# Moving the value products of the second self attention from its first heads into its key and query stage

### Which function is being tuned?

```python
x_n = x / jnp.maximum(norm, 1e-12) * DIM ** 0.5 * gamma
qkv = (x_n @ w_qkv).reshape(b, n, HEADS + 2 * KV_HEADS, DIM_HEAD)
q, k, v = ...                                    # 16 query heads, 4 key heads, 4 value heads
q = q * cos + _rotate_half(q) * sin
k = k * cos + _rotate_half(k) * sin
k, v = jnp.tile(k, (1, 1, GQA, 1)), jnp.tile(v, (1, 1, GQA, 1))
sim = jnp.einsum('bihd,bjhd->bhij', q * DIM_HEAD ** (-0.5), k)
attn = jax.nn.softmax(jnp.where(causal_mask, -jnp.finfo(sim.dtype).max, sim), axis=-1)
out = jnp.einsum('bhij,bjhd->bihd', attn, v).reshape(b, n, DIM_INNER) @ w_out
```

### What does the change do?

The two products of values are issued in the front stage: the first after the stack of keys 0, the second after the keys of tile 3. Their copies on ScalarE follow the key copies 0 and 1, each now with a wait for the scale of its rows. The stacks use PSUM banks 0, 1, 4 and 5 in place of 0, 1, 6 and 7, since the products of values take 6 and 7.

```diff
-        STACK_RING, ACC_BANKS = (0, 1, 6, 7), (6, 7)
+        STACK_RING, ACC_BANKS = (0, 1, 4, 5), (6, 7)
...
             a1_pe_keys(pe, 1)
             a1_pe_key_stack(pe, 0)
+            a1_pe_v(pe, 0)
             a1_pe_keys(pe, 2)
             a1_pe_query_stack(pe, 0)
             a1_pe_key_stack(pe, 1)
             a1_pe_keys(pe, 3)
+            a1_pe_v(pe, 1)
             a1_pe_query_stack(pe, 1)
...
             a1_act_key_hi(act, 0)
+            a1_act_v(act, 0)
             a1_act_query_hi(act, 0)
             a1_act_key_hi(act, 1)
+            a1_act_v(act, 1)
             a1_act_query_hi(act, 1)
...
                 t = 2 * i + j
+                act.wait_ge(*when("rs", ("A1", t)))
                 ins = act.activation(V1[:, t, :], ...)
...
             for i in range(AHEAD):
                 a1_pe_scores(pe, i)
-            a1_pe_v(pe, 0)
             for i in range(NH):
...
                 turn(pe, ("A1", "pT", i), a1_probs(i), PT_RING)
-                if i == 0:
-                    a1_pe_v(pe, 1)
                 if i == 3:
                     x1_pe_context(pe, QJOB - 1, "k", ACC_BANKS)
...
-                if h < 2:
-                    a1_act_v(act, h)
                 if h == 2:
                     x1_act_context(act, QJOB - 1)
```

### What did one profiled run look like?

One profiled execution on the slowest core, in us unless ns is written; L12 is line 12 of the kernel. 1 busy time (PEld: TensorE's weight loads), 2 busy tenths in 40 slices (PEclk: granted clock), 3 DMA queues, 4 the chain that ended last, 5 costly groups with the idle time before them and its releaser, 6 DMA issues.

```text
span 713.7 us, 10322 instructions; the slowest of 8 cores (705.3 to 713.7 us)
## 1 busy us (share of the span) xinstructions
PE 631.8 (89%) x3718; PEld 477.4 (67%) x3718; DVE 500.3 (70%) x804; ACT 364.4 (51%) x565; POOL 156.8 (22%) x124
## 2 busy tenths in 40 slices
PE   7998999999999885899999988658967896989898
PEld 3785554778887664678888766527855473776676
DVE  4886476556368775489999879498367457775594
ACT  5433688412224142578877867553244403787572
POOL 2002231312242127112111331063234007000000
PEclk8989999999989998899999999979998999899999
DMA  7497876332040133887699999664100483741842
GB/s 210 148 252 197 214 167 216 95 136 75 0 148 22 68 110 132 265 279 266 224 325 311 340 334 322 233 183 163 63 0 1 126 170 119 183 113 39 294 170 74
DMA packets 51682, 121.08 MB, mean 170 GB/s; under 512 B 8160, under 2 KB 28192, under 8 KB 43312
## 3 DMA queue, kind: packets, MB, share of 16 engines
q1 hardware_dynamic: 45008, 99.19, 45.1%
q0 software_dynamic: 4464, 17.31, 7.6%
q10 hardware_dynamic: 2160, 3.93, 1.4%
HBM read 111.10 MB, written 18.61 MB: 182 GB/s over the span
## 4 chain that ended last, share of the span: by engine, by line
PE 60%; issue 12%; DVE 11%; DMA 7%; ACT 6%; POOL 4%; SPq 1%; ACTq 0%; POOLq 0%; DVEq 0%
PE PSUM L479 39%; PE PSUM L496 4%; DMA RAW<-weights_in,more_i 3%; PE PSUM L796 2%; PE PSUM L2460 2%; POOL f_rows_in L1426 2%; PE PSUM L762 2%; PE PSUM L2267 1%; ACT PB L2608 1%; ACT WR L451 1%; PE PSUM L2082 1%; PE PSUM L2080 1%; PE PSUM L784 1%; DVE st L528 1%; PE PSUM L975 1%
## 5 line engine op out<-in xcount | busy, mean ns | idle before, releaser
L479 PE MATMUL PSUM<-WR,XT 128*128 128x512 f32 (+1 forms) x792 | 187.6, 389 | 3.0 <-DVE XT L506 1.3
L479 PEld LDWEIGHTS PSUM<-WR,XT 128*128 128x128 f32 x792 | 144.9, 194 | 33.3 <-issue 4.4
L479 PE MATMUL PSUM<-WR,SRC 128*128 128x512 f32 x336 | 85.4, 408 | 5.7 <-DVE XT L506 4.1
L479 PEld LDWEIGHTS PSUM<-WR,SRC 128*128 128x128 f32 x336 | 64.4, 196 | 20.3 <-issue 7.2
L464 POOL TENSOR_TENSOR WR<-RAW,WR 128x2048 fp32r<-128x2048 f32 x11 | 51.5, 4686 | 89.0 <-DVE WR L438 88.6
L496 PE MATMUL PSUM<-ident,PB 128*128 128x128 f32 x292 | 44.9, 289 | 17.1 <-DVE PB L2332 5.7
L464 DVE TENSOR_TENSOR WR<-RAW,WR 128x2048 fp32r<-128x2048 f32 (+1 forms) x31 | 51.7, 1692 | 5.6 <-ACT WR L451 5.6
L496 PEld LDWEIGHTS PSUM<-ident,PB 128*128 128x128 f32 x292 | 35.4, 147 | 27.9 <-DVE PB L2332 7.4
L451 ACT ACTIVATE WR<-RAW 128x2048 fp32r<-128x2048 f32 (+1 forms) x27 | 40.6, 1528 | 19.0 <-DMA RAW<-weights_in 9.9
L501 ACT ACTIVATE XT<-PSUM 128x512 fp32r<-128x512 f32 x49 | 27.8, 598 | 41.6 <-PE PSUM L496 40.6
L845 DVE TENSOR_REDUCE nmx<-PSUM 128x1 f32<-128x384 f32 (+3 forms) x48 | 27.6, 593 | 21.6 <-PE PSUM L763 21.0
(11 more groups left out here) (321 smaller groups left out, 1307.7 us busy)
## 6 DMA issues: line engine op xcount, KB each, us to landing
RAW<-weights_in SPq DMA_DIRECT2D x34, 1024.0 KB, 7.2
Q<-weights_in SPq DMA_DIRECT2D x8, 1024.0 KB, 7.1
ROW<-weights_in SPq DMA_DIRECT2D x5, 1024.0 KB, 7.5
CT<-ctxT_in SPq DMA_DIRECT2D x17, 256.0 KB, 4.1
f_rows_in<-idle_rows SPq DMA_DIRECT2D x2, 1920.0 KB, 9.0
QS<-f_rows_in SPq DMA_DIRECT2D x15, 256.0 KB, 7.6
f_rows_out<-PB ACTq DMA_DIRECT2D x15, 256.0 KB, 5.9
k_hl<-SRC SPq DMA_DIRECT2D x14, 256.0 KB, 4.2
```

The lines of the kernel that those rows point to most:

```text
L479: ins = pe.matmul(dst, lhs(l, kb), rhs(r, kb), start=first and kb == 0 and n == 0, stop=last and kb == blocks - 1 and n == 2)
```

### How fast was the old version?

| | |
|---|---|
| time, median of 3 runs | 716.59 us (713.58 to 719.57) |
| profiled execution: its own time / span of its slowest core | 715.48 / 713.7 us |
| spans of the 8 cores | 705.3 to 713.7 us |
| busy TensorE / VectorE / ScalarE / GpSimd | 631.8 (89%) / 500.3 (70%) / 364.4 (51%) / 156.8 us (22%) |
| chain that ended last | TensorE 60%, issue 12%, VectorE 11%, DMA 7%, ScalarE 6%, GpSimd 4% |
| subtraction on VectorE, 128x512, one operand in PSUM (L506) | x49, mean 685 ns |
| subtraction on GpSimd, 128x2048, in SBUF (L464) | x11, mean 4686 ns |

### What was expected?

TensorE was taken to bound the stage of stacks, busy 10.70 of 11.00 us. Stacks +5.8, heads -5.8, VectorE's subtraction -3.9 and clock -2.7 gave -6.6 us: 710.0 us, range 704.5 to 715.5.

### Faster or slower?

New time over old: 0.9881, so faster.

The changed kernel takes 707.2 us (median of 16 runs, 704.23 to 713.69), the kernel before 716.56 us in the same runs. The ratio is 0.9881 with a 95% interval of 0.9856 to 0.9905, which is 8.5 us less (6.8 to 10.3). Some executions of a kernel show a lower granted clock on one die and take up to 8% longer; they count in the medians and not in the ratios. The forecast was 710.0 us, 704.5 to 715.5.

What follows compares the result with a forecast made beforehand.

Steps and rivals of the forecast that it cites:

- VectorE held by GpSimd: Among the heads: GpSimd's split of A1o0 delays VectorE's context tile subtraction; moving it saves 3.9 us, 4.56 to about 0.7.
- The clock: Behind TensorE's wait for head 2: 7.2 us of work at granted clock 0.60 shrinks by about 2.7 us at full clock.
- Stall and clock together: Among the heads: the shorter context tile subtraction, 3.9 us, plus TensorE's work at full clock, 2.7 us.
- The front's price: In the stage of stacks: TensorE has no hole, so the two products of values, 2.9 us each, lengthen it by 5.8 us.
- the sum: Stacks and heads together: +5.8 - 5.8 - 3.9 - 2.7 = -6.6 us.
- Nothing given back: Behind the heads: everything follows by semaphores and shifts along; A1o1's split still meets the later heads.
- The other side: Stacks lengthen by 5.8 us, heads return nothing because VectorE stays held by another GpSimd operation or the context tile; about 722 us.

### Why was the forecast right, and which term was mis-sized?

Two ways are spoken of below, each the median of the eight cores: the front, from ScalarE's last centred tile to the first score's minimum, and the heads' way, from there to VectorE's rows of the context tile.

**Main cause.** The change took 8.5 us (6.8 to 10.3) off 716.6 mainly because GpSimd's split of the output weights A1o0 moved from among the heads to under the stacks, where it is over before the heads begin: 6.4 us of the heads' way hang on it. That split waits for the second product of values, the last reader of its slot. Two single edits show it. In the changed kernel, with only this split put back among the heads, the ratio to the kernel before was 0.9989 (0.9959 to 1.0018): the gain was gone. In the kernel before, with only this split cut to 8 of 512 columns, it was 0.9940 (0.9916 to 0.9963). The products' own move is worth what is left: nothing clear of noise while VectorE is held (-0.8 us, -2.9 to +1.3), and some 4 us once it is not (from 0.9940 to 0.9881, whose intervals leave anything from about 1 to 8 us; the front and the heads' way together have 2.7 us for it).

**VectorE held by GpSimd: right.** The forecast had the context tile's subtraction fall from 4.56 to about 0.7 us; it took 0.69. The held operation need not be that one: with the split put back it was the division of head 2, 4.53 us for 0.49. The Trainium skill, in "SBUF — State Buffer", Who interferes with whom, says that a VectorE instruction with two SBUF inputs contends with a GpSimd instruction that reads SBUF, that the copying and scalar forms may too, and that the one issued later blocks. By that rule this trace agrees: two-input and scalar operations on SBUF were held until GpSimd was done, and the stacks' subtraction with an operand in PSUM took 0.69 us under GpSimd's 4.59.

**The clock: right in kind, a little large.** The forecast gave it 2.7 us. In the kernel before, TensorE waited 5.96 us and over the next 7.3 us its mean granted clock was 0.60, most of it at the lower of its levels of 1.2 and 2.4 GHz. Kept busy in that wait with idle matmuls, it did the same work at full clock and the heads' way fell by 2.4 us (22.7 to 20.2), with VectorE held as before. Stall and clock together were forecast at 6.6 us; with the split cut short the heads' way fell by 6.4 (22.7 to 16.3).

**The front's price: mis-sized, and with it the sum.** The step "there is no hole for the products of values there, so the two lengthen that stage by 5.8 us" failed. The front grew by 3.3 us (24.9 to 28.2), while the heads did lose about the products' whole time (16.3 to 10.7 us between the two kernels in which VectorE is not held). So moving them was worth some 2 us by these ways, and not nothing. The sum came out at 8.5 us and not 6.6 because of it: the front cost 2.5 us less than forecast, and the heads' way gave 12.0 for a forecast 12.4. The products themselves had the forecast's size: the matmuls of the keys of tile 3 took 1.62 us alone and 4.51 with a product behind them. What the forecast missed is that the short matmuls of the stacks did not run at their pace. It read one stretch of one core, 10.70 of 11.00 us busy, and took it for the stage. All eight cores have stretches there in which TensorE stands idle inside a run of short matmuls, with nothing to wait for. The chain of waits of core 5 in the kernel before (start, us, what):

```profile
499.58 0.22 PE PSUM L2080 x8
499.80 0.20 PE PSUM L2082 x4
500.00 2.82 issue
502.82 0.30 PE PSUM L2082 x2
...
505.86 1.62 PE PSUM L479 x12
```

and that core's stretch, busy 21.64 of 24.80 us:

```profile
core 5: us, PE busy (x) PEld busy (x) DVE busy (x) ACT busy (x) POOL busy (x), PEclk, DMA share, GB/s
493.00:517.80 24.80, 21.64 (x559) 19.73 (x560) 10.98 (x21) 5.51 (x10) 6.61 (x3) 1.00 0.40 141
```

The idle stretches add up to 0.45 to 2.8 us a core, 1.35 on average; the changed kernel has none inside its stacks, and one of 0.37 us in one core, inside the keys of tile 3 and their product. The short matmuls around them are slower too. The 128 between the keys of tiles 2 and 3 took 4.3 to 7.9 us in the kernel before and 3.63 in every core of the changed one (core 5: 6.85 us, and 4.03 with its idle stretch taken off), and the last 320 took 8.9 to 10.0 us and 8.87. Together that is 2.3 us a core on average, and 5.8 less 2.3 is the 3.5 us by which the mean of the fronts grew. One core lost part of this to a lower granted clock.

Idle matmuls as long as the products, put where the products went, lengthened the front by 4.1 us and left 0.34 us of idle stretches a core; put behind the stacks they lengthened it by 5.6 us and left 1.9. That the place takes them away is shown. What they are, the transfers tell. Core 5 moved a block of instructions (queue 8, kind "instruction", 16384 bytes) that started at 500.56 and took 0.92 us, here in a view of 500.5 to 500.6 us (packets, MB, share of 16 engines):

```profile
q8 instruction: 1, 0.02, 57.8%
```

TensorE's idle stretch of 2.82 us ends at 502.82, 1.34 us after that block had landed. So it is with all 55 idle stretches that the fronts of the seven kernels measured here show, in all their cores: each ends 1.22 to 1.56 us after such a block, where about 6% of moments picked at random in the fronts do so. By this timing the idle stretches are TensorE waiting for its instructions; no run changed the fetch itself. It also fits the place: in the last run of core 5 the blocks start 3.4 to 3.5 us apart (508.58, 512.00, 515.46), about the time that 128 of these matmuls take (3.63 us), so by this estimate a product, 24 matmuls in 2.9 us, uses up far less of a block and lets the next one catch up. Why a block comes late in one core and not in another stays open. The Trainium skill, in "Runtime: NRT & Kernel Launch", Instruction fetch mechanics, says that an engine's instructions are fetched in blocks of 16 KiB ahead of use and that the cost of a block's boundary is mostly hidden. The size of the blocks agrees with this trace; in runs of such short matmuls the cost is not hidden, with up to 2.8 us in the open.

The medians of the fronts also mix two clocks. In five cores of the kernel before and three of the changed one the mean granted clock of the front was 0.93 to 0.94, with a part at the lower level near its start, as in core 0 of the kernel before:

```profile
497.00:501.00 4.00, 4.00 (x53) 3.74 (x56) 2.97 (x7) 0.60 (x1) 0.85 (x1) 0.59 0.87 304
```

In the changed kernel such a core's front is 29.0 to 29.2 us and not 27.9. Between the cores at full clock alone the front grew from 24.6 to 27.9 us, so the clock is not what made the price small.

**Nothing given back: right.** The forecast had everything behind the heads shift along. From the context tile's rows to the end it is 171.8 us before and 171.7 after, and 171.5 to 172.3 in all five experiments. The split of the next weights, A1o1, still meets the later heads: a division takes 3.95 us there, before and after.

**The other side did not come.** The forecast's way to about 722 us, another hold that keeps VectorE and leaves only the front's price, would have needed the split to stay among the heads. With it put back by hand the kernel was no slower than before (ratio 0.9989): the front had grown by 3.6 us and the heads' way had still given up 5.2 (22.7 to 17.5).

### What carries over to other kernels?

When a piece of work moves, ask first what waits for it, and where that second piece will then run: here it was GpSimd's 6.5 us, and they were free beside VectorE work that reads PSUM and cost 3.9 us, and the clock behind them, beside VectorE work whose operands are all in SBUF. Read the room in a stage from its whole length and from all cores: idle stretches that the profile puts down to "issue" inside runs of very short matmuls can vanish when longer matmuls are put between them. Lay them beside the blocks of instructions that the DMA records show. And a wait of about 6 us on TensorE cost more here than itself, another 2.4 us at the lower clock.

### What did the runs show of the hardware that was not expected?

- TensorE stood idle 0.2 to 2.8 us at a time inside runs of short matmuls (weights 128x32, 128 columns) with no semaphore between them, in all eight cores of the kernel before, and inside the stacks of no core of the changed one. Each of these stretches, and of those in the five experiments, ended 1.22 to 1.56 us after a block of 16384 bytes of instructions had landed.
- GpSimd is held as well: with its split put back among the heads and VectorE's operations meeting it, its cast took 2.16 us where 1.89 is usual, and its subtraction 4.82 in place of about 4.55.
- Which VectorE operation is held is a matter of half a microsecond: the context tile's subtraction slipped in ahead of GpSimd's with 1.03 us, and the next operation paid 4.53.
